# First layer's scan: B products by VectorE from the banks, part of each C product on GpSimd; the choice of experts by chunks

## The chip, the cores and the metric

One core of a Trainium2 chip. The metric is the device time of the program in microseconds, the median of several runs.

## The reference

A decoder of two layers, hidden size 256, on x of 32 sequences of 56 tokens (1792 tokens, float32). Each layer adds a token mixer, an attention over a context of 1500 rows and a feed-forward block, each followed by a layer norm. Two blocks matter here.

The first layer's mixer is a selective state-space scan over 96 channels with 16 states each. For every sequence, channel d and state n it runs h_t = exp(delta_t A[d,n]) h_(t-1) + (delta_t u_t) B_t[n] and gives y_t[d] = sum over n of h_t C_t[n], plus u_t D[d].

The last block is a mixture of experts. A router gives 32 scores per token through a sigmoid; the scores plus a bias are grouped in eights of four, the four groups with the largest sum of their two best are set to zero, the best 8 of the rest are chosen, and their scores, normalized to a sum of 2.5, weigh the outputs silu(x Wg) * (x Wu) Wd of the chosen experts (128 inner columns each). A shared expert of 256 inner columns is added for every token.

## The kernel before

Engines run their own instruction streams and meet at semaphores. Tokens lie in 16 tiles of 112, or in NCH = 4 chunks of CHUNK = 448 columns.

*Scan.* The 96 x 16 states are MG = 12 groups of 128 partitions by 1792 columns. Per group i and chunk, `spread_rows` (TensorE, L1555 and L1556) spreads delta and delta times u over the partitions with two products each (leading part and remainder) into banks 4 and 5, or 6 and 7 for odd chunks. ScalarE turns the first bank into m_da with Exp (L1019) and copies the second to m_dr (L953); m_rpe then frees both banks, so TensorE is at most two chunks ahead. GpSimd multiplies the whole m_dr by m_bb, the rows of B, into m_dbu (L1313). VectorE runs the scan m_h (L653) and multiplies all 1792 columns by m_cc, the rows of C (L656), one group after the other. After every third group `add_states` (L1565) sums the weighted states on TensorE into banks 0 to 3. Ahead of the loop the remainders m_dllo and m_dulo of the first half are GpSimd's (L1304, L1307), of the second half VectorE's (L642, L645). m_bb and m_cc share no memory with what the scan writes.

*Choice.* After the last layer norm TensorE computes all router products (L1943) into one bank; one Exp on ScalarE (L1266) follows; VectorE then runs the choice over all 16 tiles in one chain (L875 to L914), TensorE turns the result (L1990), ScalarE copies it to r_wt, and SP stores it to route_rows in DRAM (L543). Only then are its rows loaded, one per expert and chunk, spread over 128 partitions (e_tw, L519). Two rows of ones stand in r_wt for the two halves of the shared expert, numbers 32 and 33. GpSimd's remainders of the inputs, e_xlo (L1460), lie over x_feat and so wait for all router products.

*Experts.* NEX = 34 passes for each chunk. TensorE's order is down(e), gate_up(e + 2), down(e + 1), ...: 12 products of 448 columns for gate-up (L1958) and 6 for down (L1969). For each expert ScalarE runs Silu (L1243), copies the leading parts of the weights of expert e + 2 and of e_h (L953); VectorE runs e_up = bank times e_tw (L923), e_h (L927) and the remainder e_hlo (L929); GpSimd the remainders of the weights (L1465, L1470). SP's queue holds, per expert e: the row load (after e_up of e - 2), the gate-up weights of e + 2, the down weights of e + 1. Weights and rows have two buffers each. At a chunk's end ScalarE copies the outputs (e_y), TensorE turns them (L1978) and VectorE adds four tiles to x_tok (L559). On every engine but GpSimd the first three chunks are an outer loop around the loop over experts, and the last chunk is a loop of its own.

## Time and profile before

| | |
|---|---|
| median of 3 runs | 2783.83 us (2778.21 to 2784.49) |
| profiled execution | 2774.22 us, its span 2772.3 us |
| busy share | TensorE 90%, VectorE 59%, GpSimd 52%, ScalarE 44% |
| scan stage | 105.6 to 216 us of the span |
| router to first down product | 2176.7 to 2233.1 us |
| experts | 2233.1 to 2758 us |

Shares are of the whole span and hide that stages have different limits: in the scan stage VectorE is busy all the time, in the experts TensorE is. A timeline row gives start and duration; an idle time in brackets belongs to the row's engine and names what ended it.

### The profile page before, as it was taken

The page shows a single profiled execution, that of the slowest core. Times are in us where ns is not written, and L with a number is a line of the kernel's source. Part 1 is how long each engine was busy: PE and PEld are TensorE (multiplying, and loading weights), DVE is VectorE, ACT ScalarE, POOL GpSimd, SP SyncE. Part 2 cuts the span into 40 slices and gives each one's busy share as a digit, 9 for nine tenths or more (in the row PEclk, how much of TensorE's full clock was granted, in tenths as well). Part 3 has the DMA queues.
Part 4 walks back from the last instruction along what each step waited for, and adds up shares of the span by engine and source line. Part 5 has one row for each costly group of instructions (what it writes and reads, how often), then busy time and mean ns, then how long its engine had stood idle before and what let it go on. Part 6 is the DMA issues. An engine that isn't in the chain of part 4 may idle for free. (4 is left out here: it accounts for less than half of the span.)

```text
span 2772.3 us, 53063 instructions
## 1 busy us (share of the span) xinstructions
PE 2502.5 (90%) x16921; PEld 1671.0 (60%) x16921; DVE 1644.8 (59%) x2591; ACT 1231.4 (44%) x2433; POOL 1441.6 (52%) x1200
## 2 busy tenths in 40 slices
PE   5667999699999999999999998899888589999997
PEld 2444666355555555555555655777666478888886
DVE  4896777555566556656563323566455646666665
ACT  3442222355554555455454112344344256666654
POOL 0571565466676666666664000454255246566664
PEclk8566999799999999999999999999699689999998
...
DMA packets 97668, 122.43 MB, mean 44 GB/s; under 512 B 18481, under 2 KB 75405, under 8 KB 97614
## 3 DMA queue, kind: packets, MB, share of 16 engines
...
## 5 line engine op out<-in xcount | busy, mean ns | idle before, releaser
L1091 ACT ACTIVATE b_pt<-ps 125x448 f32<-125x448 f32 x768 | 393.9, 547 | 407.3 <-PE ps L1683 386.8
L1366 POOL TENSOR_TENSOR b_sum<-b_pt 125x448 f32<-125x448 f32 x384 | 432.0, 1145 | 216.4 <-PE ps L1708 196.8
L730 DVE TENSOR_REDUCE b_mx<-ps 128x1 f32<-128x500 f32 x672 | 402.2, 671 | 161.0 <-PE ps L1667 161.0
L1699 PE MATMUL ps<-b_pt,b_kvr 125*64 125x448 f32 x1536 | 331.0, 551 | 12.4 <-ACT q_ctx L953 12.4
L1681 PE MATMUL ps<-q_all,b_khi 128*125 (+1 forms) x768 | 300.7, 392 | 3.6 <-DMA b_q<-b_mrow 2.4
L1465 POOL TENSOR_TENSOR e_gulo<-e_wgu,e_guhi 128x512 fp32r<-128x512 f32 x136 | 192.0, 1412 | 173.4 <-ACT e_guhi L953 171.6
L1683 PE MATMUL ps<-b_q,b_klo 128*125 128x448 f32 x768 | 281.4, 366 | 0.0
L1667 PE MATMUL ps<-b_khi,b_q 96*128 96x500 f32 x672 | 255.2, 430 | 5.4 <-DVE b_khi L725 5.4
L1958 PE MATMUL ps<-e_xhi,e_guhi 128*128 (+1 forms) x544 | 201.0, 370 | 10.4 <-issue 10.4
L722 DVE TENSOR_TENSOR b_klo<-ps,b_khi 64x375 fp32r<-64x375 f32 x128 | 69.9, 546 | 235.1 <-ACT b_khi L953 233.2
L1423 POOL TENSOR_TENSOR n_km<-n_kf,n_hm 128x448 f32<-128x448 f32 x128 | 115.7, 935 | 163.4 <-ACT n_kf L953 163.4
L1958 PE MATMUL ps<-e_xhi,e_gulo 128*128 (+1 forms) x544 | 200.5, 369 | 0.0
L1958 PE MATMUL ps<-e_xlo,e_guhi 128*128 (+1 forms) x544 | 200.1, 368 | 0.0
L1699 PEld LDWEIGHTS ps<-b_pt,b_kvr 125*64 125x64 f32 x1536 | 95.8, 136 | 162.3 <-issue 120.6
L929 DVE TENSOR_TENSOR e_hlo<-e_h,e_hhi 128x448 fp32r<-128x448 f32 x136 | 128.4, 944 | 87.8 <-ACT e_hhi L953 87.8
L1681 PEld LDWEIGHTS ps<-q_all,b_khi 128*125 128x125 f32 x768 | 143.5, 187 | 53.4 <-issue 23.7
L1470 POOL TENSOR_TENSOR e_dlo<-e_wd,e_dhi 128x256 fp32r<-128x256 f32 x136 | 145.6, 1071 | 50.4 <-ACT e_dhi L953 50.4
L1667 PEld LDWEIGHTS ps<-b_khi,b_q 96*128 96x128 f32 x672 | 120.8, 191 | 84.3 <-issue 39.1
L698 DVE TENSOR_TENSOR a_prod<-ps,a_rope 96x448 f32<-96x448 f32 x256 | 141.5, 612 | 33.8 <-PE ps L1614 26.0
L1683 PEld LDWEIGHTS ps<-b_q,b_klo 128*125 128x125 f32 x768 | 144.3, 188 | 19.0
L1324 POOL TENSOR_TENSOR a_rot<-a_prod 96x448 f32<-96x448 f32 x64 | 73.6, 1149 | 150.0 <-PE ps L1623 97.4
L927 DVE TENSOR_TENSOR e_h<-e_up,e_act 128x448 f32<-128x448 f32 x136 | 111.2, 818 | 64.6 <-ACT e_act L1243 56.9
...
## 6 DMA issues: line engine op xcount, KB each, us to landing
e_wgu<-in_W_exp SPq DMA_DIRECT2D x136, 256.0 KB, 2.7
e_tw<-route_rows SPq DMA_DIRECT2D x136, 224.0 KB, 3.3
e_wd<-in_W_exp SPq DMA_DIRECT2D x136, 128.0 KB, 2.4
...
b_rrep<-b_rec SPq DMA_DIRECT2D x256, 28.0 KB, 1.8
...
```

The lines of the kernel that those rows point to most:

```text
L698: ins = v.tensor_tensor(a_prod[:, q, k, :].rearrange("p (b s) -> p b s", s=S), ps[0:HALFQ, 2 * q + half, 0:CHUNK].rearrange("p (b s) -> p ...
L730: v.tensor_reduce(b_mx3[:, j, k // 3, k % 3:k % 3 + 1], ps[:, k % 3, 0:4 * KP], AX.X, ALU.max).then_inc(b_mxd.sem, 1)
L929: v.tensor_tensor(e_hlo[:, j, :], e_h[:, j, :], e_hhi[:, j, :].bitcast(F32), ALU.subtract).then_inc(e_hl.sem, 1)
L1091: nc.scalar.activation(b_pt[:, c % 4, CHUNK * g:CHUNK * g + CHUNK], ps[0:KP, 3 + (2 * c + g) % 3, 0:CHUNK], ACT.Exp).then_inc(b_exp.sem, 1)
L1366: ins = p.tensor_tensor(b_sum[:, half], b_pt[:, 2 * u % 4, half], b_pt[:, 2 * u % 4 + 1, half], ALU.add)
L1465: p.tensor_tensor(e_gulo[:, j, :], e_wgu[:, j, :], e_guhi[:, j, :].bitcast(F32), ALU.subtract).then_inc(e_gul.sem, 1)
L1470: p.tensor_tensor(e_dlo[:, j, :], e_wd[:, j, :], e_dhi[:, j, :].bitcast(F32), ALU.subtract).then_inc(e_dl.sem, 1)
L1667: mm(ps[:, r, 0:4 * KP], b_q[0:MROW, nj, 128 * i:128 * i + 128], b_khi[0:MROW, nj, 4 * KP * r:4 * KP * r + 4 * KP], start=True, stop=True) ...
L1681: mm(bank, b_khi[:, j, KP * c:KP * c + KP], q_all[:, :, bass.ds(S * b, S)].rearrange("p (i g) s -> p g i s", g=2)[:, g, :, :], start=True, ...
L1683: mm(bank, b_klo[:, j, KP * c:KP * c + KP], b_q[:, j, CHUNK * g:CHUNK * g + CHUNK], start=False, stop=True).then_inc(b_st.sem, 1)
L1699: ins = mm(ps[64 * g:64 * g + 64, 6, 0:CHUNK], b_kvr[:, c, :], b_pt[:, c % 4, CHUNK * g:CHUNK * g + CHUNK], start=c == 0, stop=c == KC - 1 ...
L1958: ins = mm(ps[:, 2 * w + j, 0:CHUNK], m, x, start=n == 0, stop=n == len(parts) - 1)
```

## The change

In the scan VectorE multiplies each chunk of delta times u by B straight from its bank (`drive`), ScalarE copies nothing, and the banks are freed by both. GpSimd has no B product; it multiplies the first POOL_COLS = 1120 columns of each group's states by C, VectorE the other 672, after the next group's four drives. All remainders ahead of the loop are VectorE's. `add_states` waits for both engines.

The router's result is taken by chunks: a bank, a semaphore count and an Exp for each. `choose(c, part)` holds the old chain for four tiles, in 20 parts. The parts of chunk 0 run ahead of the first expert; those of chunk c + 1 between VectorE's experts 2 to 21 of chunk c. `turn_choice`, `choice_out` and `keep_choice` bring a chunk's rows to DRAM. Experts are taken in the order 32, 33, 0, 1, ..., 31, the first two with rows of ones from an input. The loads, leading parts and remainders of the first two experts' weights are issued before the last layer norm. The loops over chunks are unrolled. The arithmetic is the same.

```diff
+POOL_COLS = 1120
...
+ROUTE_PARTS = 20
...
-        def load_routing(c, e, j):
+        def load_routing(c, row, e, j):
             sp.wait_ge(e_upr.sem, e_upr.at(NEX * c + e - 1))
-            sp.dma_start(e_tw[:, j, :], rw_dram[e, bass.ds(CHUNK * c, CHUNK)].partition_broadcast(128)
-                         ).then_inc(e_tld[j].sem, 16)
+            sp.dma_start(e_tw[:, j, :], row.partition_broadcast(128)).then_inc(e_tld[j].sem, 16)
+
+        def keep_choice(c):
+
+            cols = slice(CHUNK * c, CHUNK * c + CHUNK)
+            sp.wait_ge(r_te.sem, r_te.at(c + 1))
+            sp.dma_start(rw_dram[:, cols], r_wt[:, cols]).then_inc(r_st.sem, 16)
 
         def load_chunk(c, last):
 
-            with sp.Fori(0, NEX // 2 - 1) as i:
-                for j in range(2):
-                    e = 2 * i + j
-                    load_routing(c, e, j)
-                    load_gate_up(NEX * c + e + 2, e + 2, j)
-                    load_down(NEX * c + e + 1, e + 1, 1 - j)
+
+            cols = slice(CHUNK * c, CHUNK * c + CHUNK)
+            for e in range(2):
+                load_routing(c, a["c_ones"][e, cols], e, e)
+                load_gate_up(NEX * c + e + 2, e, e)
+                load_down(NEX * c + e + 1, 0 if e else NE + 1, 1 - e)
+            if c == 0:
+                keep_choice(0)
+            sp.wait_ge(r_st.sem, r_st.at(16 * (c + 1)))
+            for lo, hi in ((1, NEX // 2 - 2), (NEX // 2 - 2, NEX // 2 - 1)):
+                with sp.Fori(lo, hi) as i:
+                    for j in range(2):
+                        e = 2 * i + j
+                        load_routing(c, rw_dram[e - 2, cols], e, j)
+                        load_gate_up(NEX * c + e + 2, e, j)
+                        load_down(NEX * c + e + 1, e - 1, 1 - j)
+                if lo == 1 and not last:
+                    keep_choice(c + 1)
             for j in range(2):
...
+        load_gate_up(0, NE, 0)
+        load_gate_up(1, NE + 1, 1)
+        load_down(0, NE, 0)
+        for c in range(NCH):
+            load_chunk(c, c == NCH - 1)
...
+        def drive(i, c):
+
+            cols = slice(CHUNK * c, CHUNK * c + CHUNK)
+            dve.wait_ge(m_rpm.sem, m_rpm.at(NCH * i + c + 1))
+            v.tensor_tensor(m_dbu[:, i % 2, cols], ps[:, 5 + 2 * (c % 2), 0:CHUNK], m_bb[:, cols], ALU.mult).then_inc(m_dbe.sem, 1)
+
+        def scan(i):
+
             dve.wait_ge(m_rpe.sem, m_rpe.at(NCH * (i + 1)))
-            dve.wait_ge(m_dbu_rdy.sem, m_dbu_rdy.at(i + 1))
+            dve.wait_ge(m_dbe.sem, m_dbe.at(NCH * (i + 1)))
...
+        def weigh(i):
+
+            h = m_h[:, i % 4, POOL_COLS:T]
             dve.wait_ge(m_scan.sem, m_scan.at(i + 1))
-            v.tensor_tensor(m_h[:, i % 4, :], m_h[:, i % 4, :], m_cc[:], ALU.mult).then_inc(m_hc.sem, 1)
+            v.tensor_tensor(h, h, m_cc[:, POOL_COLS:T], ALU.mult).then_inc(m_hc.sem, 1)
+
+        for c in range(NCH):
+            drive(0, c)
+        for i in range(MG):
+            scan(i)
+            if i + 1 < MG:
+                drive(i + 1, 0)
+                drive(i + 1, 1)
+            if i + 1 < MG:
+                drive(i + 1, 2)
+                drive(i + 1, 3)
+            weigh(i)
...
+        def choose(c, part):
+
+            ts = slice(TPC * c, TPC * c + TPC)
+            one = lambda t: t[:, ts]
+            quad = r_sb[:, ts, :].rearrange("p t (g e) -> p (t g) e", e=4)
+            f2 = lambda t: t[:, ts].rearrange("p t g -> p (t g)")
+            f3 = lambda t: t[:, ts].rearrange("p t g e -> p (t g) e")
...
+        for part in range(ROUTE_PARTS):
+            choose(0, part)
...
+            if not last:
+                for part in range(ROUTE_PARTS):
+                    expert(NEX * c + 2 + part, part % 2)
+                    choose(c + 1, part)
+            with dve.Fori(1 if last else 1 + ROUTE_PARTS // 2, NEX // 2) as i:
                 for j in range(2):
                     expert(NEX * c + 2 * i + j, j)
...
                                      ps[:, bank, 0:CHUNK].rearrange("p (b s) -> p b s", s=S)[:, :, 1:S],
-                                     ACT.Exp, scale=m_a[:, g:g + 1])
-                copy(m_dr[:, i % 2, CHUNK * c:CHUNK * c + CHUNK], ps[:, bank + 1, 0:CHUNK]).then_inc(m_rpe.sem, 1)
+                                     ACT.Exp, scale=m_a[:, g:g + 1]).then_inc(m_rpe.sem, 1)
...
+            if layer == 1 and stages == 6:
+                gate_up_leading(0, 0)
+                gate_up_leading(1, 1)
+                down_leading(0, 0)
...
+            act.wait_ge(r_mm.sem, r_mm.at(c + 1))
+            nc.scalar.activation(r_m[:, TPC * c:TPC * c + TPC, :].rearrange("p a b -> p (a b)"), ps[0:TILE, 4 + c, 0:TPC * NE],
+                                 ACT.Exp, scale=-1.0).then_inc(r_ex.sem, 1)
+        def choice_out(c):
...
+            copy(r_wt[0:NE, CHUNK * c:CHUNK * c + CHUNK], ps[0:NE, 7, 0:CHUNK]).then_inc(r_te.sem, 1)
+
+        choice_out(0)
+        for c in range(NCH - 1):
+            with act.Fori(0, NEX // 2 - 2) as i:
+                for j in range(2):
+                    expert(NEX * c + 2 * i + j, j)
+            choice_out(c + 1)
+            with act.Fori(NEX // 2 - 2, NEX // 2) as i:
                 for j in range(2):
                     expert(NEX * c + 2 * i + j, j)
...
+        pool.wait_ge(m_bce.sem, m_bce.at(2 * NCH))
         for i in range(MG):
-            pool.wait_ge(m_rpe.sem, m_rpe.at(NCH * (i + 1)))
-            if i >= 2:
-                pool.wait_ge(m_scan.sem, m_scan.at(i - 1))
-            p.tensor_tensor(m_dbu[:, i % 2, :], m_dr[:, i % 2, :], m_bb[:], ALU.mult).then_inc(m_dbu_rdy.sem, 1)
+            h = m_h[:, i % 4, 0:POOL_COLS]
+            pool.wait_ge(m_scan.sem, m_scan.at(i + 1))
+            p.tensor_tensor(h, h, m_cc[:, 0:POOL_COLS], ALU.mult).then_inc(m_hcp.sem, 1)
...
-        pool.wait_ge(r_mm.sem, r_mm.at(1))
         for c in range(NCH):
+            pool.wait_ge(r_mm.sem, r_mm.at(c + 1))
             pool.wait_ge(e_xh.sem, e_xh.at(c + 1))
             cols = slice(CHUNK * c, CHUNK * c + CHUNK)
             p.tensor_tensor(e_xlo[:, :, cols], x_feat[:, :, cols], e_xhi[:, :, cols].bitcast(F32), ALU.subtract
                             ).then_inc(e_xl.sem, 1)
...
                 if NCH * i + c >= 2:
                     pe.wait_ge(m_rpe.sem, m_rpe.at(NCH * i + c - 1))
+                    pe.wait_ge(m_dbe.sem, m_dbe.at(NCH * i + c - 1))
...
             pe.wait_ge(m_hc.sem, m_hc.at(MQ * (k + 1)))
+            pe.wait_ge(m_hcp.sem, m_hcp.at(MQ * (k + 1)))
...
+                ins = mm(ps[0:TILE, 4 + t // TPC, NE * (t % TPC):NE * (t % TPC) + NE], x_feat[:, k, TILE * t:TILE * t + TILE],
+                         r_w[:, k, :], start=k == 0, stop=k == KD - 1)
+            if t % TPC == TPC - 1:
+                ins.then_inc(r_mm.sem, 1)
...
+        def turn_choice(c):
+
+            pe.wait_ge(r_sel.sem, r_sel.at(c + 1))
+            if c:
+                pe.wait_ge(tail_used.sem, tail_used.at(5 * NT + TPC * (c - 1)))
+            else:
+                pe.wait_ge(r_ex.sem, r_ex.at(NCH))
+            take_waits()
+            for s in range(TPC):
+                ins = nc.tensor.transpose(ps[0:NE, 7, TILE * s:TILE * s + TILE], r_m2[:, TPC * c + s, :],
+                                          ident[0:TILE, 0:TILE])
+            ins.then_inc(r_tr.sem, 1)
+
...
+        turn_choice(0)
...
+            if not last:
+                turn_choice(c + 1)
+            if c == 0:
+                pe.wait_ge(e_xl.sem, e_xl.at(NCH))
...
+        for c in range(NCH):
+            chunk(c, c == NCH - 1)
```

## Rows read from the trace of the kernel before

**Rows 1.** Timeline, one period of the scan stage: start us, us, engine, line, operation, count, [idle before].

```profile
181.53 3.88 DVE L653 TENSOR_TENSOR_SCAN m_h<-m_da,m_dbu 128x1792 f32<-128x1792 f32 x1
...
181.60 7.61 POOL L1313 TENSOR_TENSOR m_dbu<-m_dr,m_bb 128x1792 f32<-128x1792 f32 x1 [1.88 <-ACT m_dr L953]
...
185.44 0.63 ACT L1019 ACTIVATE m_da<-ps,m_a 128x440 f32<-128x440 f32 x1 [3.92 <-DVE m_h L653]
...
191.02 3.88 DVE L653 TENSOR_TENSOR_SCAN m_h<-m_da,m_dbu 128x1792 f32<-128x1792 f32 x1
```

**Rows 2.** Tiles m_h and m_dbu: duration ns min/median/max, first and last start us, forms.

```profile
L656 DVE TENSOR_TENSOR m_h<-m_h,m_cc x12: 2025/5650/5670, 109.5 to 213.8; 128x1792 f32<-128x1792 f32 x12
...
L1313 POOL TENSOR_TENSOR m_dbu<-m_dr,m_bb x12: 4022/7607/7627, 101.4 to 202.4; 128x1792 f32<-128x1792 f32 x12
```

**Rows 3.** Stretch 102 to 106 us: busy us (instructions) of each engine, TensorE's clock, DMA.

```profile
102.00:106.00 4.00, 4.00 (x12) 2.99 (x11) 0.40 (x1) 2.95 (x6) 3.47 (x1) 0.50 0.00 0
```

**Rows 4.** Timeline: from a chunk's first weight load to its exponential, cold and warm.

```profile
99.86 0.29 PEld L1555 LDWEIGHTS ps<-m_dlhi,m_rep 96*128 96x128 f32 x1 [0.27 <-ACT m_dr L953]
...
101.76 0.63 ACT L1019 ACTIVATE m_da<-ps,m_a 128x440 f32<-128x440 f32 x1 [0.46 <-PE ps L1556]
...
200.14 0.19 PEld L1555 LDWEIGHTS ps<-m_dlhi,m_rep 96*128 96x128 f32 x1 [0.25 <-ACT m_dr L953]
...
201.26 0.63 ACT L1019 ACTIVATE m_da<-ps,m_a 128x440 f32<-128x440 f32 x1
```

**Rows 5.** Timeline, hand-over from the router to the first expert's down product.

```profile
2176.74 9.68 PE L1943 MATMUL ps<-r_w,x_feat 128*112 128x32 f32 x64 [0.79 <-ACT x_feat L953]
...
2186.55 8.79 POOL L1460 TENSOR_TENSOR e_xlo<-x_feat,e_xhi 128x896 fp32r<-128x896 f32 x4 [29.54 <-PE ps L1943]
...
2215.87 0.69 DVE L914 TENSOR_TENSOR r_m<-r_m,r_rden 112x512 f32<-112x512 f32 x1
...
2220.38 0.28 SPq L543 DMA_DIRECT2D route_rows<-r_wt  x1
...
2227.32 0.35 SPq L519 DMA_DIRECT2D e_tw<-route_rows  x1
...
2233.12 1.11 PE L1969 MATMUL ps<-e_hhi,e_dhi 128*128 128x448 f32 x2 [13.34 <-ACT e_hhi L953]
```

**Rows 6.** Timeline of TensorE: down products four experts apart, then nineteen experts apart.

```profile
2336.44 0.65 PE L1969 MATMUL ps<-e_hhi,e_dhi 128*128 128x448 f32 x2
...
2351.47 0.65 PE L1969 MATMUL ps<-e_hhi,e_dhi 128*128 128x448 f32 x2
...
2681.53 0.57 PE L1969 MATMUL ps<-e_hhi,e_dhi 128*128 128x448 f32 x2
...
2751.20 0.57 PE L1969 MATMUL ps<-e_hhi,e_dhi 128*128 128x448 f32 x2
```

**Rows 7.** Groups by line and shape, 2240 to 2765 us: busy us, mean ns, idle before, releaser.

```profile
L1243 ACT ACT_TABLE_LOAD x50 | 64.2, 1283 | 27.0 <-PE ps L1958 26.5
```

**Rows 8.** Tile e_up: the product of a bank with routing weights, over all experts.

```profile
L923 DVE TENSOR_TENSOR e_up<-ps,e_tw x136: 606/624/627, 2231.1 to 2751.5; 128x448 f32<-128x448 f32 x136
```

**Rows 9.** Timeline, VectorE's first and last instruction of one expert, last chunk.

```profile
2681.93 0.62 DVE L923 TENSOR_TENSOR e_up<-ps,e_tw 128x448 f32<-128x448 f32 x1 [0.79 <-PE ps L1958]
...
2683.92 0.99 DVE L929 TENSOR_TENSOR e_hlo<-e_h,e_hhi 128x448 fp32r<-128x448 f32 x1 [0.65 <-ACT e_hhi L953]
```

**Rows 10.** Timeline, the first scan.

```profile
105.60 3.89 DVE L653 TENSOR_TENSOR_SCAN m_h<-m_da,m_dbu 128x1792 f32<-128x1792 f32 x1 [8.83 <-POOL m_dbu L1313]
```

**Rows 11.** Groups by line and shape, 2176 to 2234 us: the comparisons of the choice.

```profile
L892 DVE TENSOR_TENSOR r_c<-r_g 112x64 f32<-112x64 f32 x16 | 3.5, 221 | 0.0
```

**Rows 12.** Timeline of TensorE, the first two down products after a chunk's end.

```profile
2364.53 0.67 PE L1969 MATMUL ps<-e_hhi,e_dhi 128*128 128x448 f32 x2 [0.95 <-ACT e_hhi L953]
...
2371.29 0.68 PE L1969 MATMUL ps<-e_hhi,e_dhi 128*128 128x448 f32 x2 [2.57 <-ACT e_hhi L953]
```

**Rows 13.** Tile e_tw: time from the issue of a routing row's load to its landing.

```profile
DMA to landing us min/median/max: 3.0/3.3/4.0
```

More of the change, by code:

```diff
@@ L889, in _ @@
-        other = r_g1[:].unsqueeze(2).broadcast_to([TILE, NT, NG, NG])
-        own = r_g1[:].unsqueeze(3).broadcast_to([TILE, NT, NG, NG])
-        for t in range(NT):
-            v.tensor_tensor(r_c1[:, t, :, :], other[:, t, :, :], own[:, t, :, :], ALU.is_gt).then_inc(ch.sem, ch.one())
-            v.tensor_tensor(r_c2[:, t, :, :], other[:, t, :, :], own[:, t, :, :], ALU.is_equal).then_inc(ch.sem, ch.one())
-        dve.wait_ge(ch.sem, ch.all())
-        c3 = lambda t: t[:].rearrange("p t g e -> p t (g e)")
@@ L903, in _ @@
-        for t in range(NT):
-            v.max(r_top[:, t, :], r_m[:, t, :]).then_inc(ch.sem, ch.one())
-        dve.wait_ge(ch.sem, ch.all())
-        for t in range(NT):
-            v.match_replace(r_m2[:, t, :], r_top[:, t, :], r_m[:, t, :], NEG).then_inc(ch.sem, ch.one())
-        dve.wait_ge(ch.sem, ch.all())
-        step(v.tensor_scalar(r_m2[:], r_m2[:], NEG / 2, None, ALU.is_lt))
-        step(v.tensor_tensor(r_m[:], r_m2[:], r_s[:], ALU.mult))
-        step(v.tensor_reduce(r_den[:], r_m[:], AX.X, ALU.add))
@@ L934, in chunk @@
             expert(NEX * c + 1, 1)
-            with dve.Fori(1, NEX // 2) as i:
+            if not last:
[3 more added lines that the diff above has]
+            with dve.Fori(1 if last else 1 + ROUTE_PARTS // 2, NEX // 2) as i:
                 for j in range(2):
@@ L943, in _ @@
         expert(0, 0)
-        with dve.Fori(0, NCH - 1) as c:
-            chunk(c, False)
-        chunk(NCH - 1, True)
+        for c in range(NCH):
+            chunk(c, c == NCH - 1)
         norm(6)
@@ L1201, in finish, with gate_up_leading, down_leading @@
             copy(n_yt[:, j, :, :], ps[:, 1, 256:256 + 2 * TILE].rearrange("p (k n) -> p k n", k=2)).then_inc(n_ye.sem, 1)
+        def gate_up_leading(u, j):
+            act.wait_ge(e_ld[j].sem, e_ld[j].at(8 * (u - j) + 16))
+            act.wait_ge(e_gu.sem, e_gu.at(u - 1))
+            copy(e_guhi[:, j, :], e_wgu[:, j, :]).then_inc(e_guh.sem, 1)
+        def down_leading(u, j):
+            act.wait_ge(e_dld[j].sem, e_dld[j].at(8 * (u - j) + 16))
+            act.wait_ge(e_dn.sem, e_dn.at(u - 1))
+            copy(e_dhi[:, j, :], e_wd[:, j, :]).then_inc(e_dh.sem, 1)
         act.wait_ge(n_zero.sem, n_zero.at(3))
@@ L1451, in _ @@
             return
-        pool.wait_ge(xt_rdy.sem, xt_rdy.at(6 * NT))
-        pool.wait_ge(r_mm.sem, r_mm.at(1))
-        for c in range(NCH):
-            pool.wait_ge(e_xh.sem, e_xh.at(c + 1))
-            cols = slice(CHUNK * c, CHUNK * c + CHUNK)
-            p.tensor_tensor(e_xlo[:, :, cols], x_feat[:, :, cols], e_xhi[:, :, cols].bitcast(F32), ALU.subtract
-                            ).then_inc(e_xl.sem, 1)
         def gate_up_rest(u, j):
@@ L1475, in _ @@
         down_rest(0, 0)
+        pool.wait_ge(xt_rdy.sem, xt_rdy.at(6 * NT))
+        for c in range(NCH):
+            pool.wait_ge(r_mm.sem, r_mm.at(c + 1))
+            pool.wait_ge(e_xh.sem, e_xh.at(c + 1))
+            cols = slice(CHUNK * c, CHUNK * c + CHUNK)
+            p.tensor_tensor(e_xlo[:, :, cols], x_feat[:, :, cols], e_xhi[:, :, cols].bitcast(F32), ALU.subtract
+                            ).then_inc(e_xl.sem, 1)
         with pool.Fori(0, NEX * NCH // 2 - 1) as i:
@@ L1575, in _ @@
         pe.wait_ge(m_rpe.sem, m_rpe.at(NCH * MG))
+        pe.wait_ge(m_dbe.sem, m_dbe.at(NCH * MG))
         with pe.Fori(0, NT // 2) as i:
@@ L1986, in _ @@
         gate_up(0, 1, 1)
-        pe.wait_ge(r_sel.sem, r_sel.at(1))
-        for c in range(NCH):
-            for s in range(TPC):
-                ins = nc.tensor.transpose(ps[0:NE, 4 + c, TILE * s:TILE * s + TILE], r_m2[:, TPC * c + s, :],
-                                          ident[0:TILE, 0:TILE])
-            ins.then_inc(r_tr.sem, 1)
+        turn_choice(0)
         def chunk(c, last):
@@ L2012, in chunk @@
             turn_outputs(c)
-        pe.wait_ge(r_te.sem, r_te.at(NCH))
-        pe.wait_ge(e_xl.sem, e_xl.at(NCH))
-        with pe.Fori(0, NCH - 1) as c:
-            chunk(c, False)
-        chunk(NCH - 1, True)
+        for c in range(NCH):
+            chunk(c, c == NCH - 1)
         norm(6)
```

165 lines of the change are left out of this document (77 added, 88 removed).

## Prediction

> **What bounds the kernel now.** The page shows TensorE busy for 90% of the span, but the change sits where that is not so. I read the scan stage first (one period of the timeline, then TensorE's clock), then the hand-over into the experts, then the experts' steady state.
>
> *Scan.* One group of state rows costs 191.02 − 181.53 = 9.49 us on VectorE, without a gap: a scan of 3.88 and a product with C of 5.65 [rows 1]. The same product takes 2.03 when GpSimd is idle, and GpSimd's product with B takes 4.02 alone and 7.61 in this period [rows 1, 2]. The rows add up only if the two engines take turns: GpSimd starts 0.07 us after the scan and ends at 189.21, 3.77 after the scan's end; VectorE's product ends 1.88 later. 3.88 + 3.77 + 1.88 = 9.53. So two operands in SBUF on VectorE exclude GpSimd, and the stage is a queue of three. TensorE is slow here: in 102 to 106 us it is busy all the time at 0.50 of its clock, 1.2 GHz [rows 3]. From the first weight load after a free bank to the exponential that uses the chunk are 1.90 us cold and 1.12 warm [rows 4]; a chunk is four products of 448 columns, at 1.2 GHz 0.373 each, so cold chunks come 1.49 apart.
>
> *Hand-over.* The router's products start at 2176.74 and take 9.68; the choice for all 1792 tokens ends at 2215.87 + 0.69 = 2216.56; the store of the routing rows is issued at 2220.38 and followed by the first row load only at 2227.32; the first down product of an expert starts at 2233.12 [rows 5]. Nothing but two gate-up products runs in between.
>
> *Experts.* Four experts take 2351.47 − 2336.44 = 15.03 us in the first chunks and 19 experts 2751.20 − 2681.53 = 69.67 in the last, so 3.76 and 3.67 each; TensorE is busy throughout. The slower ones have a table load for Silu every second expert (50 in this stretch, none in the last chunk) [rows 6, 7].
>
> **The change part by part.** The sum is against the profiled execution's 2774.2 us (span 2772.3, 1.9 around it); the median of the runs is 2783.8, 9.6 above it. I take the difference as the same for both.
>
> *B products from the banks.* VectorE now multiplies four chunks of 448 from PSUM, GpSimd's pass over 1792 columns and ScalarE's copies go. Nearest row for one: e_up, PSUM times SBUF, 448 columns, 0.606 to 0.627 us in 136 instances although GpSimd works beside most of them [rows 8]; so 0.62, and GpSimd doesn't hold it up. The Trainium skill ("VectorE: DVE Perf Modes", the errata table) charges an instruction that reads PSUM 62 cycles, 65 ns, more than one from SBUF, which speaks against moving this to the banks: 48 of them would be 3.1 us more. The rows don't show it: e_up costs the same 0.62 as the products from SBUF in [rows 9].
>
> What matters more is that VectorE now frees the bank. The two bank pairs hold chunks 0 and 1 of the next group at the scan's end; chunk 2 is written only after VectorE has taken chunk 0. With the scan's end as zero, cold: chunk 0 taken at 0.62, chunk 2 ready at 0.7 + 1.9 = 2.6, taken 2.7 to 3.3, chunk 3 ready at 4.1, taken by 4.8, then 672 columns of the C product (2.03 × 672/1792 = 0.76) to 5.5, then the scan, 3.88: period 9.4. GpSimd's 1120 columns (4.02 × 1120/1792 = 2.5) end at 2.6 and are hidden by the wait for chunks. Busy time alone would be 3.88 + 2.5 + 0.76 = 7.1; TensorE's cold turnaround takes the rest. Warm: chunk 2 at 1.8, chunk 3 at 2.8, period about 8.0. The group before which the state sums run has its chunks 0 and 1 late, but the clock has risen: about 8.6. The mean is 9.1: **−0.4 × 11 = −4.3 us**. At the start, GpSimd's first pass of 4.02 goes from in front of the first scan at 105.60 [rows 10]: chunk 3 was ready a chunk before 101.76, at 100.3; plus 0.62 gives 100.9: **−4.7**. The two remainders moved to VectorE (1.1 each) replace GpSimd's, which had stopped VectorE just as long: nothing. At the end the last C product is split but runs in turn, 2.5 + 0.76 against 2.03: **+1.2**. Scan: −7.8. Bounds: period 7.1 to 9.5, so −31 to −4.
>
> *Choice by chunks, shared experts first.* The exponential for chunk 0 can start after a quarter of the router's products, 2179.2; GpSimd's four remainder passes of about 2 (8.79 for four, partly in turn with VectorE) now start there too and exclude VectorE until the last, which waits for the last router product at 2186.4, ends at 2188.5. By then some four steps of the choice are done. The rest is about 31 small instructions. The nearest row is a comparison of 64 columns, 0.22 [rows 11]: 6.8 us, so chosen at 2195.3. Both gate-up products of the first two experts, 24 × 0.373 = 9.0 at most from 2186.4, end then too. Turn, copy, table load, Silu, product, leading part: 0.8 + 0.6 + 1.3 + 0.55 + 0.7 + 0.65 = 4.6. First down product at 2199.8 against 2233.12: **−33.3**. The first two experts take ones loaded long before. The third needs the store (57 KB against 238, 2 to 6.9 us, from nothing but its bytes and from [rows 5]) and a load; at 2203 to 2207.5 it comes no later than its gate-up product plus TensorE's other expert (3.6 us of cover): nothing. Weight loads, leading parts and remainders of the first experts move ahead of the last norm, where ScalarE and GpSimd wait anyway: nothing. Bounds −38 to −27.
>
> *The other three choices.* 60 parts on VectorE; the 31 instructions and the first ones, some 8 us a chunk, 0.4 a part. VectorE's work on one expert spans 2684.91 − 2681.93 = 2.98 of 3.67 us [rows 9], so in chunks 1 and 2 a part fits into 0.69. In chunk 0, with table loads, only the expert that waits for Silu has room: **+2** (0 to +9). The turns are on TensorE's full queue: 4 transposes, 0.5 × 3 = **+1.5**.
>
> *Table loads.* Before, an outer loop is entered with Exp's table and every inner pass loads Silu's; the last chunk's loop, entered with Silu's, loads none [rows 7]. Unrolled, chunks 1 and 2 are entered like the last: 34 × 0.09 × 2 = 6.1, and at two chunk ends the load's delay goes, 0.95 each (the stop of 2.57 behind the residuals stays [rows 12]): **−8** (0 to −9).
>
> *A new wait on SP.* keep_choice(c+1) sits before the row load of expert 30, in SP's one queue. It waits for ScalarE's choice_out, which stands behind expert 29 and behind TensorE's turn, itself behind gate-up 30. Take G as the end of gate-up 29: gate-up 30 ends at 3.7, turn 4.2, copy 4.9, store and load issued by 5.7, a row lands 3.0 to 4.0 us after issue [rows 13], 9.3; then e_up, e_h, leading part: 11.2. TensorE wants expert 30's down product at G + 3.7 + 0.5 + 1.2 + 2.4 = 7.8. Stall 3.4, three times; the row load used to be issued some 8 us earlier. Behind it in the queue the weights for expert 32 are late too, but in time for a gate-up product that is itself delayed. The clock may fall in such a stop; eight products at 0.373 instead of 0.20 are 1.4, of which I take 0.5: **+3.9 × 3 = +11.7** (0 to +18).
>
> Sum: −7.8 − 33.3 + 2 + 1.5 − 8 + 11.7 = −33.9. Profiled 2740; median **2750**.
>
> **The rivals.**
> A, *TensorE stays warm in the scan*. VectorE's shorter queue could raise TensorE's share. Period 8.0, another −12: 2738. Against it: TensorE was busy all of 102 to 106 us and stayed at 1.2 GHz [rows 3]. The Trainium skill ("TensorE: Matmul & The Clock Gate", Part 1) says that the clock follows how busy TensorE has just been and rises after sustained work; by that rule the stage should have been warm already, and the trace differs.
> B, *no stop at expert 30*, because ScalarE and SP run further ahead than I think: −11.7, 2738.
> C, *table loads stay, or chunk 0's parts hit VectorE's full queue*: +8 or +7: 2758 to 2765.
> D, *a product from the bank also excludes GpSimd*. Then the four wait until 2.6, and the chain of 4.8 starts there: period 11.9, +2.8 × 11 = +31, 2781, no change. Against it stands the narrow spread of e_up.
> E, *slower*: each of the 60 parts waits for GpSimd's weight remainder (1.3 to 1.4 us, two operands in SBUF on both sides) and carries it into the next expert. It decides from 33.9/60 = 0.57 us uncovered per part. A full hit is 0.4 + 1.4 − 0.69 = 1.1: +67, 2817. Against it: 14 experts a chunk have no part and recover.
> That the choice isn't really split (everything of chunk 0 still behind the last router product) is inside −27.
>
> **Numbers.** Forecast 0.47 (its own range 2740 to 2760), A 0.14, B 0.14, C 0.14, D 0.04, E 0.04, others 0.03. Most of it lies below 2765 and above 2728; the unknown ends of the scan and the stops stretch it: 2722 to 2768 holds eight in ten. A measurement here tells 0.3% (8 us) from nothing. Faster: forecast, A, B, C and part of the rest, 0.92; same 0.04 (D); slower 0.04 (E).
>
> **What would show it.** Right: scans about 9.1 apart with TensorE mostly at 0.50; products from the bank 0.62, the third waiting for TensorE; first down product 33 us nearer to the router's; table loads 15 or so, in chunk 0 alone; a stop of TensorE of 3 to 4 us at expert 30 of three chunks, with e_up waiting for the row load. Wrong: scans 8.0 or 11.9 apart; no stop; parts of the choice longer than 1 us with TensorE waiting for e_hhi in chunks 1 and 2. The forecast fails as a whole if the hand-over gives back less than 25 us.

## The result, and the profile after

The changed kernel takes 2755.82 us in the median of 5 runs (2752.74 to 2761.08), against 2783.83 for the kernel before. The ratio is 0.991, with a 95% interval of 0.9891 to 0.9928: faster by 28 us, where the forecast had 34. Between the two profiled executions the span fell by 20.2 (2772.3 to 2752.1), 13.7 less than the forecast's sum. I take the trace apart first.

The totals of the page (busy us, share, instructions) show only that ScalarE and GpSimd have less to do (before, 1231.4 and 1441.6):

```profile
PE 2504.2 (91%) x16921; PEld 1678.2 (61%) x16921; DVE 1638.7 (60%) x2704; ACT 1163.2 (42%) x2352; POOL 1378.8 (50%) x1198
```

**Scan stage.** The timeline of the changed kernel, an ordinary period and then the one before scan 4 (TensorE's spread products left out). L673 is the scan, L665 the product from the bank, L1373 and L680 GpSimd's and VectorE's shares of the C product, L1625 the state sums:

```profile
119.99 3.88 DVE L673 TENSOR_TENSOR_SCAN m_h<-m_da,m_dbu 128x1792 f32<-128x1792 f32 x1
...
123.79 1.13 DVE L665 TENSOR_TENSOR m_dbu<-ps,m_bb 128x448 f32<-128x448 f32 x2
123.96 2.57 POOL L1373 TENSOR_TENSOR m_h<-m_h,m_cc 128x1120 f32<-128x1120 f32 x1 [6.65 <-DVE m_h L673]
...
126.41 0.62 DVE L665 TENSOR_TENSOR m_dbu<-ps,m_bb 128x448 f32<-128x448 f32 x1 [1.48 <-PE ps L1615]
...
127.90 0.62 DVE L665 TENSOR_TENSOR m_dbu<-ps,m_bb 128x448 f32<-128x448 f32 x1 [0.87 <-PE ps L1615]
...
128.44 0.85 DVE L680 TENSOR_TENSOR m_h<-m_h,m_cc 128x672 f32<-128x672 f32 x1
...
129.20 3.88 DVE L673 TENSOR_TENSOR_SCAN m_h<-m_da,m_dbu 128x1792 f32<-128x1792 f32 x1
...
137.00 3.60 PE L1625 MATMUL ps<-m_h,m_sum 128*32 128x448 f32 x24
137.11 0.62 DVE L665 TENSOR_TENSOR m_dbu<-ps,m_bb 128x448 f32<-128x448 f32 x1 [0.87 <-PE ps L1615]
...
137.65 0.85 DVE L680 TENSOR_TENSOR m_h<-m_h,m_cc 128x672 f32<-128x672 f32 x1
...
140.77 3.89 DVE L673 TENSOR_TENSOR_SCAN m_h<-m_da,m_dbu 128x1792 f32<-128x1792 f32 x1 [2.27 <-PE ps L1625]
```

The ordinary period is as forecast: 129.20 − 119.99 = 9.21 where 9.4 was expected, the third and fourth bank products wait for TensorE (1.48 and 0.87), and a bank product of 0.62 runs beside GpSimd's 2.57. TensorE's granted clock is 0.50 from 124.5 to 130.3, while an ordinary group's last two chunks are spread, and 0.67 in the mean of the eleven periods. But three periods, those before scans 4, 7 and 10 (counted from 0), take 11.57, 12.09 and 12.19: the scan waits 2.27, 2.80 and 2.89 for the state sums. The last scan starts at 210.80, so the eleven periods take 108.76 against 104.34 before (105.60 to 209.94): 4.4 us **more**, a mean of 9.89 for 9.49.

In the kernel before, the same sums were out of the way early. Its timeline around scan 3 (134.07) and scan 4 (143.57): the last spread product of group 4, then the sums, which are over four microseconds before scan 4:

```profile
132.39 0.57 PE L1556 MATMUL ps<-m_dulo,m_rep 96*128 96x448 f32 x1
...
134.30 5.17 PE L1565 MATMUL ps<-m_h,m_sum 128*32 128x448 f32 x24 [1.33 <-DVE m_h L656]
```

**Hand-over.** The timeline from the router to the first down product (times as in [rows 5]):

```profile
2175.72 9.16 PE L2004 MATMUL ps<-r_w,x_feat 128*112 128x32 f32 x64 [0.79 <-ACT x_feat L1015]
...
2177.87 0.28 ACT L1327 ACTIVATE r_m<-ps 112x128 f32<-112x128 f32 x1
...
2184.96 2.10 POOL L1534 TENSOR_TENSOR e_xlo<-x_feat,e_xhi 128x896 fp32r<-128x896 f32 x1 [0.89 <-PE ps L2004]
2185.07 2.07 DVE L942 TENSOR_TENSOR r_c<-r_g 112x64 f32<-112x64 f32 x1
...
2192.91 0.29 DVE L972 TENSOR_TENSOR r_m<-r_m,r_rden 112x128 f32<-112x128 f32 x1
...
2193.35 0.54 PE L2057 MATMUL ps<-ident,r_m 112*32 112x112 f32 x4 [1.45 <-DVE r_m L972]
2193.93 0.53 ACT L1015 ACTIVATE r_wt<-ps 32x448 f32<-32x448 f32 x1 [8.73 <-PE ps L2057]
2194.48 1.28 ACT L1307 ACT_TABLE_LOAD   x1
...
2197.73 1.08 PE L2031 MATMUL ps<-e_hhi,e_dhi 128*128 128x448 f32 x2 [3.84 <-ACT e_hhi L1015]
```

From the router's first product to the first down product are now 22.0 us (2197.73 − 2175.72) against 56.4 before (2233.12 − 2176.74): 34.4 less, forecast 33.3.

**Expert 30.** The timeline of chunk 0 where the next chunk's choice is turned (L2057), copied (r_wt), stored (L526) and only then the row of expert 30 is loaded (L520):

```profile
2310.60 0.55 PE L2057 MATMUL ps<-ident,r_m 112*32 112x112 f32 x4
...
2311.18 0.54 ACT L1015 ACTIVATE r_wt<-ps 32x448 f32<-32x448 f32 x1 [0.34 <-PE ps L2057]
...
2311.75 0.36 SPq L526 DMA_DIRECT2D route_rows<-r_wt  x1
...
2312.20 0.37 SPq L520 DMA_DIRECT2D e_tw<-route_rows  x1
...
2315.78 0.63 DVE L982 TENSOR_TENSOR e_up<-ps,e_tw 128x448 f32<-128x448 f32 x1 [4.59 <-DMA e_tw<-route_rows]
...
2317.88 0.65 PE L2031 MATMUL ps<-e_hhi,e_dhi 128*128 128x448 f32 x2 [3.06 <-ACT e_hhi L1015]
```

VectorE waits 4.59 for the row and TensorE 3.06 for what follows; the other two chunks have stops of 3.53 and 3.13. Behind the first stop, from 2317.9 to 2323.5, TensorE's granted clock is 0.70 in the mean; it was 1.00 before.

**Parts of the choice.** The groups of VectorE from 2505 to 2558 us, where every expert of chunk 2 has a part behind it (busy us, mean ns, idle before):

```profile
L986 DVE TENSOR_TENSOR e_h<-e_up,e_act 128x448 f32<-128x448 f32 x14 | 15.4, 1100 | 1.3
L988 DVE TENSOR_TENSOR e_hlo<-e_h,e_hhi 128x448 fp32r<-128x448 f32 x14 | 9.1, 652 | 9.0 <-ACT e_hhi L1015 9.0
L982 DVE TENSOR_TENSOR e_up<-ps,e_tw 128x448 f32<-128x448 f32 x14 | 8.7, 621 | 0.3
...
L947 DVE TENSOR_TENSOR r_c<-r_c,r_lt 112x256 f32<-112x256 f32 x1 | 1.0, 964 | 0.0
```

e_up no longer waits for TensorE (0.3 us in all): VectorE is the later one. e_h takes 1.10, since it starts beside GpSimd's weight remainder e_gulo and ends after it; 0.64 of waiting for ScalarE follows, then e_hlo with 0.65, and a part. The parts start beside GpSimd's other remainder, e_dlo: L947, 0.42 in the hand-over, takes 0.96 here, and over 17 experts the choice takes 14.8 us of VectorE in chunk 1 and 13.8 in chunk 2, so 0.87 and 0.81 a part. The down products of those experts are 3.71 to 3.95 us apart, 3.83 in the mean, where the last chunk has 3.68.

One part in each of chunks 0 and 1 costs more. The timeline of chunk 1, where the last of a part's three short instructions meets e_gulo:

```profile
2368.97 1.17 DVE L937 TENSOR_TENSOR r_g<-r_g,r_g 112x32 f32<-112x32 f32 x1
...
2372.18 0.67 PE L2031 MATMUL ps<-e_hhi,e_dhi 128*128 128x448 f32 x2 [0.76 <-ACT e_hhi L1015]
```

TensorE waits 0.76 for the leading part, and this interval is 4.63 long (4.76 in chunk 0).

**The account.** Each term against the forecast, from the times of the first down products of the expert passes and the rows above:

| term | forecast | measured |
|---|---|---|
| first scan (105.60 to 102.04; what lies ahead is 1.9 later by itself) | −4.7 | −5.5 |
| eleven periods | −4.3 | +4.4 |
| end of the stage (last scan to first residual, 12.8 to 14.5) | +1.2 | +1.7 |
| hand-over | −33.3 | −34.4 |
| experts: stop and turn at expert 30, three chunks | +13.2 | +16.3 |
| experts: parts of the choice | +2 | about +8 |
| experts: table loads and the rest | −8 | about −9 |
| stages that the change doesn't touch | 0 | −1.6 |
| **sum** | −33.9 | −20 |

The experts as a whole, from the first down product of the first pass to that of the last but one, took 533.1 against 518.1: +15.0. All times of the experts below are taken in this way. The stop is the excess over 3.68 of the three intervals around it (4.15 + 6.97 + 5.62 − 11.04 = 5.7, then 5.6 and 5.0). The split between parts and table loads rests on the experiment without parts. The untouched stages moved by +1.9 ahead of the scan and −3.5 between it and the router.

### The profile page after: what moved, and what is told of

It is laid out like the page before. It is cut to its first block and busy times, and to the rows that moved or that the text cites. A ratio compares the mean times of both kernels' runs of the same rounds, so it can differ in the third digit from the quotient of the medians.

```text
span 2752.1 us, 52499 instructions
## 1 busy us (share of the span) xinstructions
PE 2504.2 (91%) x16921; PEld 1678.2 (61%) x16921; DVE 1638.7 (60%) x2704; ACT 1163.2 (42%) x2352; POOL 1378.8 (50%) x1198
## 5 line engine op out<-in xcount | busy, mean ns | idle before, releaser
L1760 PE MATMUL ps<-b_pt,b_kvr 125*64 125x448 f32 x1536 | 331.0, 551 | 12.8 <-ACT q_ctx L1015 12.8
L2020 PE MATMUL ps<-e_xhi,e_guhi 128*128 128x448 f32 x544 | 202.4, 372 | 0.0
L2020 PE MATMUL ps<-e_xhi,e_gulo 128*128 128x448 f32 x544 | 201.6, 370 | 0.0
L2020 PE MATMUL ps<-e_xlo,e_guhi 128*128 128x448 f32 x544 | 201.2, 370 | 0.0
L1760 PEld LDWEIGHTS ps<-b_pt,b_kvr 125*64 125x64 f32 x1536 | 95.8, 136 | 162.6 <-issue 121.0
L1520 POOL TENSOR_TENSOR e_dlo<-e_wd,e_dhi 128x256 fp32r<-128x256 f32 x136 | 139.5, 1026 | 84.3 <-ACT e_dhi L1015 84.3
L988 DVE TENSOR_TENSOR e_hlo<-e_h,e_hhi 128x448 fp32r<-128x448 f32 x136 | 117.9, 867 | 88.1 <-ACT e_hhi L1015 88.1
L1384 POOL TENSOR_TENSOR a_rot<-a_prod 96x448 f32<-96x448 f32 x64 | 73.6, 1151 | 142.7 <-PE ps L1684 97.4
L1015 ACT ACTIVATE e_hhi<-e_h 128x448 fp32r<-128x448 f32 x136 | 78.6, 578 | 139.7 <-DVE e_h L986 139.7
```

What stands on the lines that cost most here:

```text
L988: v.tensor_tensor(e_hlo[:, j, :], e_h[:, j, :], e_hhi[:, j, :].bitcast(F32), ALU.subtract).then_inc(e_hl.sem, 1)
L1520: p.tensor_tensor(e_dlo[:, j, :], e_wd[:, j, :], e_dhi[:, j, :].bitcast(F32), ALU.subtract).then_inc(e_dl.sem, 1)
L1760: ins = mm(ps[64 * g:64 * g + 64, 6, 0:CHUNK], b_kvr[:, c, :], b_pt[:, c % 4, CHUNK * g:CHUNK * g + CHUNK], start=c == 0, stop=c == KC - 1 ...
L2020: ins = mm(ps[:, 2 * w + j, 0:CHUNK], m, x, start=n == 0, stop=n == len(parts) - 1)
```

## The experiments

Ratios are to the kernel before, measured beside each version with a median of 2780 to 2782 us. "The changed kernel" is 2755.8, ratio 0.991, beside 2783.8. So a ratio is the fairer number between versions, and medians may be off by 2 to 4 us.

### The scan's part alone

The kernel before, with VectorE's `drive`, `scan` and `weigh`, ScalarE without its copies, GpSimd's 1120 columns, all remainders ahead of the loop on VectorE; the choice and the experts as before.

> The kernel before with the scan's part of the change alone. Theory (from the two traces): in the changed kernel the first scan comes earlier, but three of its eleven periods are 11.6 to 12.2 us long, since the scan waits for the state sums, and the stage ends no earlier. So this part alone is worth nothing: 2781 to 2787 us. Rival, the forecast's own step: the scan's part is worth -7.8, so 2776, and the trace's late end of the stage is chance.

2778.4 us, ratio 0.9988 (0.9978 to 0.9997): about 3 us, less than the 0.3% that a measurement here tells from nothing. The median lies between the theory's 2781 and the rival's 2776, so it does not decide; the trace does. The eleven periods take 110.49 (100.92 to 211.41) for 104.34, and the first residual comes 2.1 us later than before (224.80 for 222.75). Its timeline has the same stops, longer:

```profile
136.36 0.62 DVE L651 TENSOR_TENSOR m_dbu<-ps,m_bb 128x448 f32<-128x448 f32 x1 [0.87 <-PE ps L1567]
136.90 0.85 DVE L666 TENSOR_TENSOR m_h<-m_h,m_cc 128x672 f32<-128x672 f32 x1
141.33 3.89 DVE L659 TENSOR_TENSOR_SCAN m_h<-m_da,m_dbu 128x1792 f32<-128x1792 f32 x1 [3.58 <-PE ps L1577]
```

So nearly the whole result is that of the choice and the experts.

### Six state buffers

```diff
+    cursor[0] = pad_base
+    m_h2 = sb("m_h2", [128, 2, T])
...
-            if i >= 4:
-                dve.wait_ge(m_ymm.sem, m_ymm.at((i - 4) // MQ + 1))
+            if i >= 6:
+                dve.wait_ge(m_ymm.sem, m_ymm.at((i - 6) // MQ + 1))
```

> The changed kernel with six buffers for the states in place of four, so that a scan needs only the sums of two groups earlier. Theory: the stops of 2.27, 2.80 and 2.89 us ahead of scans 4, 7 and 10 go, all periods are about 9.2, the stage is 8 us shorter: 2748. Rival: the sums take TensorE's time anyway, and with the wait gone the next group's chunks 0 and 1 come late by as much; then 0 to -3 us, with VectorE's first bank product waiting for TensorE in those groups.

2746.5 us, ratio 0.9866 (0.985 to 0.9883). The same place as above, in its timeline:

```profile
135.40 4.62 PE L1630 MATMUL ps<-m_h,m_sum 128*32 128x448 f32 x24
...
136.05 0.85 DVE L685 TENSOR_TENSOR m_h<-m_h,m_cc 128x672 f32<-128x672 f32 x1
136.82 3.88 DVE L678 TENSOR_TENSOR_SCAN m_h<-m_da,m_dbu 128x1792 f32<-128x1792 f32 x1
```

The scan starts while the sums run, and the period is 9.22. The eleven take 97.98 (99.95 to 197.93): 8.91 each, under the forecast's 9.1, for the next groups' chunks come faster after the sums (a period of 8.21). The wait for a buffer was what made the periods long; the rival, chunks 0 and 1 late, cost some 0.5 us (two bank products that wait 0.37 and 0.18) and was given back in the faster chunks behind.

### All C products on GpSimd, with six buffers

`weigh` goes; GpSimd multiplies all 1792 columns.

> The kernel with six buffers, and all 1792 columns of each C product on GpSimd (no share for VectorE). Theory: GpSimd's 4.02 starts at the scan's end and is over at 4.1, before VectorE has the last chunk of products from the bank at 4.65; VectorE's 0.85 goes from each period: 8.4 cold, -8 to -9 us against the six buffers' kernel, 2738, and +0.8 at the end of the last group. Rival: GpSimd's longer product still runs when the next scan is to start and VectorE waits for it, or the bank products are held up; then the periods stay at 8.9 or more and the time is 2746 or above.

2737.7 us, ratio 0.9846 (0.982 to 0.9872): 6 to 9 us better than six buffers, by ratio or median, though the two intervals of the ratio overlap. The timelines of VectorE and GpSimd:

```profile
112.66 1.13 DVE L670 TENSOR_TENSOR m_dbu<-ps,m_bb 128x448 f32<-128x448 f32 x2
115.27 0.62 DVE L670 TENSOR_TENSOR m_dbu<-ps,m_bb 128x448 f32<-128x448 f32 x1 [1.49 <-PE ps L1619]
116.77 0.62 DVE L670 TENSOR_TENSOR m_dbu<-ps,m_bb 128x448 f32<-128x448 f32 x1 [0.87 <-PE ps L1619]
117.49 3.89 DVE L678 TENSOR_TENSOR_SCAN m_h<-m_da,m_dbu 128x1792 f32<-128x1792 f32 x1
```
```profile
112.82 4.01 POOL L1377 TENSOR_TENSOR m_h<-m_h,m_cc 128x1792 f32<-128x1792 f32 x1 [4.55 <-DVE m_h L678]
121.46 4.02 POOL L1377 TENSOR_TENSOR m_h<-m_h,m_cc 128x1792 f32<-128x1792 f32 x1 [4.63 <-DVE m_h L678]
```

GpSimd is done at 116.83, while the last bank product still runs, and a period is 8.64, not the 8.4 of the expectation; the mean of eleven is 8.47, so the scan loop itself gave 4.8, of which the longer last product takes back 1.4 (last scan to the first output product, 13.4 to 14.8). The rival shows in two of the twelve scans, which take 4.27 and 4.14 for 3.89, since GpSimd's product still runs when they are due. The rest of the difference between the two traces lies outside the stage and is not the edit's: 3.3 us between the scan and the router, and 2.4 in the hand-over, where this router ran warmer (9.1 us for 12.1). The share of 672 columns that the change gave VectorE was on the path, GpSimd had room for it.

### Turn and copy four experts earlier

```diff
-            with pe.Fori(0, NEX // 4 - 1) as i:
+            with pe.Fori(0, NEX // 4 - 2) as i:
...
             if not last:
                 turn_choice(c + 1)
+            for e in range(NEX - 9, NEX - 5):
+                down(c, e, e % 2)
+                gate_up(c, e + 2, e % 2)
...
-            with act.Fori(0, NEX // 2 - 2) as i:
+            with act.Fori(0, NEX // 2 - 4) as i:
```

> The changed kernel with the turn of the next chunk's choice on TensorE and its copy on ScalarE four experts earlier; the store stays where it is in SP's queue. Theory: TensorE's stops of 3.06, 3.53 and 3.13 us near expert 30 come from the row load that stands behind the store's wait in SP's queue; here the copy is done when SP gets there, the stops go and with them the long intervals beside them: -13 to -15 us, 2742, and 0.55 for each turn stays. Rival: the turn and the copy themselves hold TensorE and ScalarE up; then the stops move four experts earlier and the time is 2756.

2741.1 us, ratio 0.9856 (0.984 to 0.9873). Turn, copy and store in its timeline:

```profile
2297.45 0.55 PE L2057 MATMUL ps<-ident,r_m 112*32 112x112 f32 x4
...
2298.04 0.53 ACT L1015 ACTIVATE r_wt<-ps 32x448 f32<-32x448 f32 x1 [1.44 <-PE ps L2057]
...
2306.07 0.36 SPq L526 DMA_DIRECT2D route_rows<-r_wt  x1
2306.53 0.37 SPq L520 DMA_DIRECT2D e_tw<-route_rows  x1
```

The copy ends 7.5 us before SP comes to the store, and TensorE has no stop there; the intervals around expert 30 are 3.66 to 3.67. The eight intervals from the 25th fell from 35.37 to 29.72.

### The store behind the chunk's last loads

The call of `keep_choice(c + 1)` moves behind the loads of expert 33; turn and copy stay.

> The changed kernel with the store of the next chunk's rows moved in SP's queue behind the last loads of the chunk; turn and copy stay where they are. Theory (the wait in SP's queue): the stops near expert 30 go, -12 to -15 us, about 2743; the first row load that needs the store comes two experts later and is in time. Rival (turn and copy): the stops stay, 2756. A third: the store now holds up the third expert of the next chunk; then a stop of 2 to 4 us appears there in three chunks and half or more of the gain is lost.

2742.6 us, ratio 0.9854 (0.9834 to 0.9874), with no wait for a row anywhere in its trace. Turn and copy stood where the change has them and cost only their 0.55; the store's wait in SP's queue was the stop. The third expert of the next chunk isn't held up either. The two cures are worth the same.

### The choice of chunks 1 to 3 left out

All parts but the last two of each chunk go, so that the experts of these chunks get weights that chose nothing.

```diff
-                    choose(c + 1, part)
+                    if part == 0:
+                        dve.wait_ge(r_ex.sem, r_ex.at(NCH))
+                    if part >= 18:
+                        choose(c + 1, part)
```

> The changed kernel without the choice of chunks 1 to 3, save its last two parts (the experts of these chunks get weights that chose nothing; the time of the rest is not touched by the values). Theory: with a part between two experts VectorE's own cycle is full (e_up 0.62, e_h 1.07 since it waits for GpSimd's weight remainder, 0.64 of waiting for ScalarE, e_hlo 0.63, a part of 0.8 to 0.97), and that is what makes an interval 3.84 to 3.87 in place of 3.68 in chunks 1 and 2. Without the parts all intervals there are 3.68, e_h 0.63; over 60 experts -7 to -9 us against the changed kernel, 2748. Rival: the longer intervals come from the unrolled code or from the loads of rows; then they stay, 2755.

2753.7 us, ratio 0.9895 (0.9869 to 0.992): only 2 us, within the noise and at the rival's 2755; by the median alone the theory would be lost. The trace shows two things. The experts took 525.2 against 533.1, as expected: the first 24 intervals of chunk 0 went from 94.09 to 91.67, and the twenty with parts of chunks 1 and 2 from 77.31 to 73.62 and from 75.65 to 73.60, together −8.2. VectorE's groups in the same stretch, 2505 to 2558:

```profile
L988 DVE TENSOR_TENSOR e_hlo<-e_h,e_hhi 128x448 fp32r<-128x448 f32 x14 | 14.1, 1004 | 9.0 <-ACT e_hhi L1018 9.0
L982 DVE TENSOR_TENSOR e_up<-ps,e_tw 128x448 f32<-128x448 f32 x15 | 9.4, 625 | 9.2 <-PE ps L2023 9.0
L986 DVE TENSOR_TENSOR e_h<-e_up,e_act 128x448 f32<-128x448 f32 x14 | 8.8, 626 | 1.3
```

e_up waits for TensorE again and e_h is back at 0.63; e_hlo, in its turn, meets GpSimd and takes 1.00 for 0.65. But the first down product came 7.9 us later in this kernel, for reasons ahead of it: the router's products started 5.6 us later and took 12.1 instead of 9.2. The windows of the router's products but for their last 0.4 us, the changed kernel and this one:

```profile
2175.70:2184.50 8.80, 8.78 (x63) 8.80 (x64) 6.11 (x8) 5.49 (x8) 6.22 (x3) 0.69 0.01 2
```
```profile
2181.30:2193.00 11.70, 11.69 (x63) 11.70 (x64) 7.87 (x11) 5.47 (x8) 6.25 (x3) 0.50 0.01 1
```

The same products at a granted clock of 0.50 (1.2 GHz) throughout rather than 0.69 in the mean. So 5.6 of the 7.9 arose ahead of the router and 2.3 from it on (24.3 to the first down product for 22.0), most likely by its clock.

### A part in the gap of each expert

```diff
             v.tensor_tensor(e_h[:, j, :], e_up[:, j, :], e_act[:, j, :], ALU.mult).then_inc(e_hr.sem, 1)
+            if part is not None:
+                choose(c, part)
             dve.wait_ge(e_hh.sem, e_hh.at(u + 1))
```

> The changed kernel with each part of the choice inside an expert, between e_h and the wait for the leading part e_hhi, in place of behind the expert. Theory: VectorE waits 0.64 there for ScalarE in every expert, and GpSimd is idle just then, so a part costs 0.2 to 0.4 of time that was lost anyway; the intervals of chunks 1 and 2 go back to 3.68 to 3.72: 2748 to 2750. Rival: the part runs into GpSimd's remainder there too, or delays e_hlo, which TensorE needs for the third pair of down products; then no gain or a loss of 0.1 to 0.3 an expert, 2756 to 2770.

2757.0 us, ratio 0.9905 (0.9882 to 0.9929), nothing gained in all, as the rival had it. By the intervals chunks 1 and 2 gained 3.2 and 1.5 (73.6 is without any part, this has 74.11 twice), but chunk 0 lost 1.8: where ScalarE has a table load in front of Silu, VectorE's e_h is late, and a part behind it delays e_hlo, for which TensorE then waits (up to 0.70). The theory took GpSimd to be idle in that gap; it is not, and single instructions of a part take up to 1.53 there. The router was at 0.50 here too.

### The first experts' leading parts back behind the Exps

`gate_up_leading` and `down_leading` of the first experts go back behind the four Exps, `gate_up_rest` and `down_rest` behind e_xlo.

> The changed kernel with the leading parts and remainders of the first experts' weights put back behind the Exps and the input remainders. Forecast's step: their early place is worth nothing by itself. Theory from the changed kernel's trace: it is worth something now: the first gate-up product would start 3.7 us later, after GpSimd's first weight remainder, and the turn of chunk 0's choice, which now waits only 1.45 for VectorE, stands behind it: +2.3, and up to +3 more since three GpSimd passes fall into the chain of the choice: 2758 to 2761. Rival: 2756, if the choice's chain covers it.

2760.8 us, ratio 0.9926 (0.9904 to 0.9948), 5 us more than the changed kernel, within the expectation. From the router to the first down product are 26.9 us; kernels whose router also ran cold have 24.3, so 2.6 are the edit's own and 2.3 the clock's (the changed kernel has 22.0).

### Five edits together, and without one of them

Six buffers, all C products on GpSimd, turn and copy earlier, parts in the gap, and the first two experts of ScalarE's chunk 0 ahead of its loop:

```diff
+            if c == 0:
+                for j in range(2):
+                    expert(j, j)
-            with act.Fori(0, NEX // 2 - 4) as i:
+            with act.Fori(int(c == 0), NEX // 2 - 4) as i:
```

> Six buffers, all of the C products on GpSimd, turn and copy four experts earlier, the parts of the choice in the gap behind e_h, and the first two experts of ScalarE's first chunk ahead of its loop, so that the loop is entered with Silu's table. If the single gains add: -18 from the scan, -14.5 from the turn, -3 to -5 from the gap (in chunks 1 and 2; in chunk 0 it lost 1.8 beside the table loads, which now go), -2 to -4 from the table loads of chunk 0: 2714 to 2719. Rival: the gains overlap or the untouched stages before the router drift by some 5 us as they did between these kernels; then 2720 to 2725.

> The same with the parts behind the expert, as the change has them. Theory: the intervals of experts with parts are 3.84 to 3.87 in all of chunks 0 to 2, since VectorE's cycle is full: +6 to +9 in the experts against the version with the gap, 2723. Rival: the gap is worth nothing once the table loads are gone, 2717.

> The same as the first with ScalarE's first chunk wholly in its loop, so that a Silu table is loaded for every second expert of chunk 0. Theory: the 15 loads come back, 0.08 to 0.1 an expert where there is no part (3.76 for 3.68) and more beside the parts in the gap (intervals of 4.1 to 4.4): +3 to +6 in chunk 0 against the first. Rival: no difference, the loads are covered.

| version | median us | ratio | experts us | chunk 0, first 24 |
|---|---|---|---|---|
| all five | 2720.1 | 0.9781 (0.9764 to 0.9798) | 508.2 | 90.9 |
| parts behind the expert | 2723.9 | 0.9798 (0.9782 to 0.9815) | 513.8 | 92.3 |
| loop entered with Exp's table | 2721.9 | 0.9783 (0.9763 to 0.9804) | 512.2 | 95.8 |

2720.1 lies just above the 2714 to 2719 of gains that simply add; its hand-over, with a cold router, is 2.3 longer than the change's. The intervals bear out the two theories: the gap is worth 5.5 us in the experts (6 to 9 were expected), the first two experts ahead of the loop 3.9 (4.9 in chunk 0, of which 1.0 is lost again elsewhere: behind a chunk's end the first version has an interval of 5.32 once more than the last). In the group of table loads at Silu's line, over the whole run, the last version has the first of these lines, the full one the second:

```profile
L1312 ACT ACT_TABLE_LOAD x13 | 16.7, 1283 | 5.6 <-PE ps L2024 5.5
```
```profile
L1312 ACT ACT_TABLE_LOAD x1 | 1.3, 1283 | 0.0
```

The medians differ by less (3.7 and 1.8), and the ratios of the last two versions cannot be told from the first: their first down products came up to 4.3 us earlier, against the effect. All five together are 36 us faster than the change by the medians and 60 us faster than the kernel before.

## Why the forecast held, and where it did not

*The hand-over* was right in size and way: choice from the first Exp on, its first steps beside GpSimd's passes (2.07 for a comparison of 0.21), chosen at 2193.2 (forecast 2195.3), and no wait at the third expert. The step "leading parts moved ahead: nothing" holds for their cost; their place is worth 2.6 us.

*The scan* is the step that failed. The forecast said: "The group before which the state sums run has its chunks 0 and 1 late, but the clock has risen: about 8.6." It looked at what the sums delay behind them on TensorE and not at who waits for the sums. Scan 4 writes the buffer of group 0, scans 7 and 10 those of groups 3 and 6, and the sums that free it stand in TensorE's queue behind all four chunks of the scan's own group. Before, ScalarE alone freed the banks: TensorE had spread group 4 by 133.0, before scan 3 began at 134.07, and the wait never showed. Once VectorE has to free them too, chunk 3 of group 4 is spread just before scan 4 is due and the sums come behind it. The term −4.3 was +4.4; with six buffers, nothing else changed, it was −6.4. The sum itself was a little off as well: eight periods of 9.4 and three of 8.6 have a mean of 9.2 and not 9.1, so −3.4. The ordinary period (9.4, was 9.21) and its limiter were right, and so nearly was the first scan: 0.8 more than −4.7, since the remainders' move, put at nothing, brought the second half of delta 1.4 us earlier (from the first m_delta to the second 12.28 for 13.68). The three long periods, 11.6 to 12.2, look like rival D's 11.9 and are not: D's bank products would wait for GpSimd.

*A product from the bank and GpSimd.* Row and runs agree: 597 to 625 ns, with two of the four beside GpSimd's product, so rival D is refuted. The Trainium skill ("SBUF — State Buffer", "SBUF: two separate sides") says why: the port pair that GpSimd uses is an exclusive lock, which VectorE needs when both its inputs lie in SBUF. By that rule the trace agrees, for the product with C still takes turns (3.2 us for GpSimd's last 1120 columns, beside VectorE's 672, against 2.57 beside bank products), and so does e_h (1.10 where it meets e_gulo). The 65 ns that the errata table of "VectorE: DVE Perf Modes" in the Trainium skill sets on a bank source did not show in 48 of these products: 0.62 against 0.63 for e_h from SBUF. The forecast drew on the wrong row for this: the SBUF product in [rows 9], e_hlo, takes 0.99, beside GpSimd. The one that bears it out is e_h, 0.626 in the median of the trace before.

*The stop at expert 30* was right in place, releaser and count. It was put at 3.9 with 0.5 for the turn on top, 4.4 in all, and measured 5.0 to 5.7: the pure stop was 3.1 to 3.5 (forecast 3.4), and the restart behind it, at a granted clock of 0.70 in the mean, gave intervals of 5.04 to 5.62, 1.4 to 1.9 over 3.68, where I had taken 0.5 us. That two different edits remove it shows the cause.

*The parts* were put at nothing in chunks 1 and 2, since "a part fits into 0.69". They cost 3.7 and 2.1 there. The size of a part was the error: 0.4 was forecast, 0.87 and 0.81 measured, as a part's first instruction takes turns with e_dlo and now and then a later one with e_gulo. That e_h goes from 0.63 to 1.06 in chunk 1 matters less, since e_hlo goes from 1.00 to 0.65 in exchange. This is rival E's mechanism at an eighth of its price (8.2 for 67): a part waits some 0.45 us, not 1.4. The sign that was named for it, a part's instruction above 1 us and TensorE waiting for e_hhi, appeared once in chunk 1 (1.17 and 0.76). In chunk 0 the parts cost 2.4 (forecast 2).

*The table loads* fell out where forecast: 15 are left, in chunk 0, and the chunk ends are 2.2, 2.2 and 0.6 us shorter. Rivals A and B are refuted by the periods and by the stop. Of C neither half came: the loads went, and chunk 0's parts cost 2.4 and not 7.

The total was nearer than its terms: two misses cost 14.9 us (periods 8.7, parts about 6), the stop 3.1, and gains of about 4 elsewhere went the other way. That the median came within 6 us of 2750 is in part luck. The profiled execution was put at 2740 and took 2753.86, 14 us more; the median was put 9.6 above it, as before the change, and lay only 2.0 above. Why the two differ so is not shown: the sum holds for one execution, the medians for five.
